# GNN stack on one core: setup reordered over three queues, and the dense tables scaled by a bound instead of a measured peak

**Profile.** How to read it: one execution, slowest core, us unless ns; L and a number is a source line. 1 busy time by engine, 2 the same in 40 slices (tenths; PEclk the granted TensorE clock), 3 DMA queues, 4 the chain that set the end, 5 groups by cost and what they waited for, 6 DMA issues and landing times. The chain is left out here.

```text
span 4104.7 us, 75786 instructions
## 1 busy us (share of the span) xinstructions
PE 3479.9 (85%) x27997; PEld 2004.8 (49%) x27997; DVE 2708.9 (66%) x6598; ACT 1161.5 (28%) x2306; POOL 1978.4 (48%) x1868
## 2 busy tenths in 40 slices
PE   2676776599999997899999999468899998999995
PEld 1455555345445453455555555234555555555553
DVE  6999998222231212788878878425898787787785
ACT  1555555000110000344444444115222222222221
POOL 0000000582000000678777777317577777777775
PEclk7999999789989997999999999676999998989997
DMA  5334333873506338323322322478422222222222
GB/s 169 59 59 80 66 59 83 331 260 142 220 32 271 127 148 313 88 63 66 63 59 60 62 59 55 115 308 307 110 49 52 43 47 42 43 47 43 43 48 32
DMA packets 482432, 443.66 MB, mean 108 GB/s; under 512 B 370419, under 2 KB 420077, under 8 KB 470793
## 3 DMA queue, kind: packets, MB, share of 16 engines
q1 hardware_dynamic: 393632, 393.20, 31.3%
q0 software_dynamic: 55200, 28.45, 6.2%
q10 hardware_dynamic: 33226, 17.08, 1.5%
HBM read 344.31 MB, written 95.88 MB: 107 GB/s over the span
## 5 line engine op out<-in xcount | busy, mean ns | idle before, releaser
L1503 POOL DMA_INDIRECT rows<-typed_table,ring x640 | 741.8, 1159 | 204.5 <-issue 194.8
L1189 PE MATMUL L_ps<-ring,L_T 128*128 128x448 fp8e4 (+1 forms) x4802 | 693.0, 397 | 79.1 <-DMA ring<-adj 62.0
L1874 PE MATMUL l_ps_g<-ring,h_part 128*128 128x512 f16 (+1 forms) x2436 | 618.5, 388 | 0.0
L1844 POOL DMA_INDIRECT ring<-typed_table,l_idxA x432 | 479.7, 1110 | 163.8 <-issue 128.6
L493 PE MATMUL cells<-keys,lows 128*128 128x294 f16 (+4 forms) x2744 | 385.9, 284 | 198.2 <-DVE keys L469 181.1
L1189 PEld LDWEIGHTS L_ps<-ring,L_T 128*128 128x128 f16 (+1 forms) x4802 | 338.5, 107 | 422.5 <-issue 75.1
L1844 POOL DMA_INDIRECT l_rows<-typed_table,l_idxA x400 | 443.5, 1109 | 121.9 <-issue 120.4
L1196 DVE SCALAR_TENSOR_TENSOR L_Y<-L_ps,L_scale,dinvB 128x448 f32<-128x448 f32 x98 | 66.9, 684 | 625.3 <-PE L_ps L1189 625.3
L469 DVE TENSOR_SCALAR keys<-iotaC,recs 128x294 f16<-128x294 f16 (+4 forms) x1960 | 462.3, 313 | 0.0
L493 PEld LDWEIGHTS cells<-keys,lows 128*128 128x128 f16 x2744 | 285.0, 141 | 297.4 <-DVE keys L469 287.6
L1531 ACT ACTIVATE sel<-ps_g 128x512 f16<-128x512 f32 x488 | 291.4, 597 | 444.6 <-PE ps_g L1526 444.6
(11 more groups left out here) (272 smaller groups left out, 4382.2 us busy)
## 6 DMA issues: line engine op xcount, KB each, us to landing
ring<-adj SPq DMA_DIRECT2D x71, 2744.0 KB, 10.7
adj<-ring SPq DMA_DIRECT2D x14, 2744.0 KB, 8.7
typed_table<-ring SPq DMA_DIRECT2D x49, 765.0 KB, 5.1
krow<-src_div_mod_rows SPq DMA_DIRECT2D x122, 256.0 KB
l_krow<-src_div_mod_rows SPq DMA_DIRECT2D x87, 256.0 KB
l_trow<-type_row SPq DMA_DIRECT2D x98, 180.0 KB
klast<-last_keys SPq DMA_DIRECT2D x122, 128.0 KB
attr<-in_he POOLq DMA_DIRECT2D x25, 512.0 KB, 8.7
```

What stands on the lines that cost most here:

```text
L1189: ins = pe.matmul(bank[at:at + rows, 0:CH], d["T"][:, k, 0:rows], ring[r][:, k, :], start=n < side, stop=n >= NT - side, tile_position=(0, ...
L1503: r_tok_[g] = r_in[b].by(pool.indirect_dma_start(rows[b][:, j, :], None, t1_dram, bass.IndirectOffsetOnAxis(ap=idxA[:, k * SUP + j:k * SUP ...
L1844: rt_tok[g] = r_in[b].by(pool.indirect_dma_start(table_rows[b][:, j, 0:RC], None, t3_dram, bass.IndirectOffsetOnAxis(ap=idxA[:, k * SUP + ...
L1874: ins = pe.matmul(ps_g[p][:, 0:HE], parts[p][0:m, j, :], hot[b][0:m, j, h * HE:(h + 1) * HE], start=j == 0, stop=j == GJ - 1)
```

**Starting point.**

| | before |
|---|---|
| device time, median of 3 (lowest to highest) | 4104.95 us (4104.19 to 4108.06) |
| profiled execution: its own time, span in the trace | 4110.41 us, 4104.7 us |
| granted TensorE clock, mean of the span (share of full speed) | 0.912 |
| busy: PE, DVE, ACT, POOL | 85%, 66%, 28%, 48% |
| pass matmuls against the ring (L1189) | x4802, 693.0 us busy |
| idle of PE just before them, and its largest part | 79.1 us, of it 62.0 us for DMA ring<-adj |

**Computes.**

```python
h = jnp.maximum(_layernorm(x, axis=-1), 0.0)
x = x + _L0_gnn_ref(h, edge_index, ...)   # 6 gcn_conv, dense layers between the third and the fourth, tanh
h = jnp.maximum(_layernorm(x, axis=-1), 0.0)
x = x + _L1_gnn_ref(h, src, dst, edge_type_8, ...)
h = jnp.maximum(_layernorm(x, axis=-1), 0.0)
x = x + _L2_gnn_ref(h, edge_index, L2_gnn_W, L2_gnn_b)   # 1 gcn_conv
h = jnp.maximum(_layernorm(x, axis=-1), 0.0)
x = x + _L3_gnn_ref(h, edge_attr_16, ..., src, dst, edge_type_90)

def gcn_conv(x, src, dst, W, b, n):
    h = x @ W
    deg = jnp.zeros((n,), x.dtype).at[dst].add(1.0) + 1.0
    dinv = jax.lax.rsqrt(deg)
    norm = dinv[src] * dinv[dst]
    agg = jax.ops.segment_sum(h[src] * norm[:, None], dst, num_segments=n)
    agg = agg + h * (dinv * dinv)[:, None]
    return agg + b
```

**Patch.** It does these things. Setup: the edge arrays are loaded in another order over three queues (SP, ACT, GpSimd), three casts go to ScalarE, the two order checks become one fused compare-and-count pass each, and the wait for the weights moves behind the checks. The zeroing of the two sum tables in DRAM moves from setup into the build stage, onto the GpSimd queue. `growth_limits` is new in setup: from the absolute weights it works out, for each pass, how much the next table can exceed the present one. Passes: the scale of the next table is found while the first two chunks of the present pass run, from the peak of the present table and that bound; each group of rows is split as soon as it is made, into the other of two table buffers; and the first groups' matmuls of the next pass are put between the last stages of the present one. The first table of layers 0 and 2 is scaled by a constant and is made in two large pieces.

```diff
+TINY, HUGE = 2.0 ** -100, 2.0 ** 100
+H_TOP = 4.0
 NEVER = -1.0e6
 KK = 8
 STACKS = -(-NT // KK)
+GROUPS = NT // TG
...
-    load(act, dstI[:, :], t["dst_pm"])
-    load(act, nextI[:, :], t["dst_next"])
-    load(act, srcI[:, :], t["src_pm"])
-    load(act, t8I[:, :], t["t8_pm"])
-    load(act, t90I[:, :], t["t90_pm"])
-    load(act, type3I[:, :], t["type_90"].rearrange("o (p k) -> (o p) k", p=P))
-    load(act, baseI[:, :], t["dst_base"].to_broadcast([P, SG]))
+    s_dsts.by(act.dma_start(dstI[:, :], t["dst_pm"]), 16)
+    s_dsts.by(act.dma_start(nextI[:, :], t["dst_next"]), 16)
+    s_dsts.by(act.dma_start(baseI[:, :], t["dst_base"].to_broadcast([P, SG])), 16)
+    dsts_in = s_dsts.by(sp.dma_start(type3I[:, :], t["type_90"].rearrange("o (p k) -> (o p) k", p=P)), 16)
     load(act, X[:, :, :], t["x"].rearrange("(t p) f -> p t f", p=P))
     loaded = load(act, W[:, :], t["wpack"])
...
-    need(sp, step(pool, pool.memset(zf[:, :], 0.0)))
-    s_sums = Counted(nc, "sums_zeroed")
-    for m, parts in ((m1_dram, 2), (m3_dram, 2)):
-        for m in m.rearrange("n s c -> (n s c)").rearrange("(h p k) -> h p k", h=parts, p=P):
-            sums_zeroed = s_sums.by(sp.dma_start(m, zf[:, :]), 16)
+    s_typed = Counted(nc, "typed_loaded")
+    s_typed.by(pool.dma_start(srcI[:, :], t["src_pm"]), 16)
+    s_typed.by(pool.dma_start(t90I[:, :], t["t90_pm"]), 16)
+    typed_in = s_typed.by(pool.dma_start(t8I[:, :], t["t8_pm"]), 16)
...
-    step(dve, dve.tensor_scalar(key2I[:, :], slin[:, :], 3, None, ALU.logical_shift_right))
-    step(dve, dve.tensor_scalar(key1I[:, :], slin[:, :], KK - 1, None, ALU.bitwise_and))
-    link(dve, dve.tensor_scalar(slin[:, :], slin[:, :], P - 1, None, ALU.bitwise_and))
-    step(dve, dve.tensor_copy(rec[:, :, 0], slin[:, :]))
+    link(dve, dve.tensor_scalar(slo[:, :], slin[:, :], P - 1, None, ALU.bitwise_and))
+    step(dve, dve.tensor_copy(rec[:, :, 0], slo[:, :]))
...
-    need(dve, loaded, p_ready)
-    step(dve, dve.tensor_copy(key2[:, :], key2I[:, :]))
-    step(dve, dve.tensor_copy(key1[:, :], key1I[:, :]))
-    step(dve, dve.tensor_copy(type3[:, :], type3I[:, :]))
+    step(dve, dve.tensor_scalar(key2I[:, :], slin[:, :], 3, None, ALU.logical_shift_right))
+    need(act, dsts_in, step(dve, dve.tensor_scalar(key1I[:, :], slin[:, :], KK - 1, None, ALU.bitwise_and)))
+    step(act, act.activation(type3[:, :], type3I[:, :], ACT.Copy))
+    step(act, act.activation(key2[:, :], key2I[:, :], ACT.Copy))
+    need(dve, typed_in)
     step(dve, dve.scalar_tensor_tensor(t90I[:, :], srcI[:, :], float(R90), t90I[:, :], ALU.mult, ALU.add))
-    need(sp, step(dve, dve.scalar_tensor_tensor(t8I[:, :], srcI[:, :], float(R8), t8I[:, :], ALU.mult, ALU.add)))
+    rows_made = step(dve, dve.scalar_tensor_tensor(t8I[:, :], srcI[:, :], float(R8), t8I[:, :], ALU.mult, ALU.add))
+    need(sp, rows_made, step(act, act.activation(key1[:, :], key1I[:, :], ACT.Copy)))
...
-    link(dve, dve.tensor_tensor(gap[:, :], nextI[:, :], dstI[:, :], ALU.subtract))
-    link(dve, dve.tensor_reduce(bad[:, 0:1], gap[:, :], AX.X, ALU.min))
-    link(dve, dve.tensor_tensor(gap[:, 0:ET - 1], dstI[:, 1:ET], dstI[:, 0:ET - 1], ALU.subtract))
-    link(dve, dve.tensor_reduce(bad[:, 1:2], gap[:, 0:ET - 1], AX.X, ALU.min))
+    step(dve, dve.scalar_tensor_tensor(gap[:, :], nextI[:, :], 0.0, dstI[:, :], ALU.add, ALU.is_lt, accum_out=bad[:, 0:1]))
+    step(dve, dve.scalar_tensor_tensor(shi[:, 0:ET - 1].bitcast(F32), dstI[:, 1:ET], -1.0, dstI[:, 0:ET - 1], ALU.add, ALU.is_lt, accum_out=bad[:, 1:2]))
...
-    h_tok = norm(loaded)
...
+    def growth_limits():
...
+        link(dve, dve.scalar_tensor_tensor(absW[:, :], W[:, c0:c1], -1.0, W[:, c0:c1], ALU.mult, ALU.max))
+        link(dve, dve.scalar_tensor_tensor(absB[:, :], W[:, b0:b1], -1.0, W[:, b0:b1], ALU.mult, ALU.max))
+        link(dve, dve.scalar_tensor_tensor(absL[:, 0:32], latent_w, -1.0, latent_w, ALU.mult, ALU.max))
+        link(dve, dve.scalar_tensor_tensor(absL[:, 32:33], latent_b, -1.0, latent_b, ALU.mult, ALU.max))
...
+        pe.matmul(flag[0:P, 0:2], size("enc1", 64), vecs[0:64, 0, :], start=True, stop=True)
+        pe.matmul(flag[0:P, 2:4], size("dec0", 64), vecs[0:64, 0, :], start=True, stop=True)
+        need(dve, step(pe, pe.matmul(flag[0:32, 4:6], size("lat0", 64), vecs[0:64, 1, :], start=True, stop=True)))
...
+        at = 8
+        for name, rows, v, Fo in (("enc2", P, 3, 64), ("dfc1", 32, 6, 64), ("dec1", P, 4, 64), ("dec2", 64, 2, F)):
+            for z in range(2):
+                pe.matmul(flag[0:1, at:at + Fo], vecs[0:rows, v, z:z + 1], size(name, rows), start=True, stop=True)
+                at += Fo
+        need(dve, step(pe, pe.matmul(flag[0:1, at:at + 64], vecs[0:F, 0, 0:1], size("enc0", F), start=True, stop=True)))
+        step(dve, dve.tensor_reduce(growth[:, 0:1], flag[0:1, at:at + 64], AX.X, ALU.max))
+        step(dve, dve.tensor_reduce(growth[:, 1:2], w("enc0_row")[:, 0:64], AX.X, ALU.max, apply_absolute_value=True))
+        step(dve, dve.tensor_reduce(growth[:, 2:8], flag[0:1, 8:8 + 6 * 64].rearrange("p (v f) -> p v f", f=64), AX.X, ALU.max))
...
+    growth_limits()
     rel_back = s_load.by(act.dma_start(relO[:, :], rel_dram.rearrange("a r c -> (a r c)").rearrange("(r k) -> r k", k=256)), 16)
+    h_tok = norm(loaded)
     need(dve, rel_back)
     split_matrix(emb, relT[0:R8, :], w("emb"))
     link(dve, dve.tensor_copy(relT[:, :].rearrange("r (o i) -> r o i", i=F), relO[:, :].rearrange("r (i o) -> r o i", o=F)))
     split_matrix(rel, relO[:, :], relT[:, :])
-    need(sp, recs, sums_zeroed, keys_stored)
+    need(sp, recs, keys_stored)
...
+    need(pool, step(pool, pool.memset(zf[:, :], 0.0)))
+    s_sums = Counted(nc, "sums_zeroed")
+    for m, parts in ((m1_dram, 2), (m3_dram, 2)):
+        for m in m.rearrange("n s c -> (n s c)").rearrange("(h p k) -> h p k", h=parts, p=P):
+            sums_zeroed = s_sums.by(pool.dma_start(m, zf[:, :]), 16)
...
+    need(sp, sums_zeroed)
...
-                T=sb(s, f"{name}_T", [P, NT, 2 * 64], F16),
-                tmp=sb(s, f"{name}_tmp", [P, NT, 64]),
-                peak=sb(s, f"{name}_peak", [P, NT // TG + 1]),
+                T=[sb(s, f"{name}_T{i}", [P, NT, 2 * 64], F16) for i in range(2)],
+                tmp=[sb(s, f"{name}_tmp{i}", [P, TG * 64]) for i in range(2)],
+                peak=sb(s, f"{name}_peak", [P, GROUPS + 1]),
                 top=sb(s, f"{name}_top", [1, 4]),
-                scale=sb(s, f"{name}_scale", [P, 2]),
+                scale=[sb(s, f"{name}_scale{i}", [P, 2]) for i in range(2)],
+                parts=[{}, {}],
+                tables=0,
...
+        def split_values(d, q, tiles, Fo, values, ready):
+            scale, n = d["scale"][q], (tiles.stop - tiles.start) * Fo
+            v = values[:, 0:n].rearrange("p (t f) -> p t f", f=Fo)
+            hi, lo = (d["T"][q][:, tiles, p * Fo:(p + 1) * Fo] for p in range(2))
+            need(act, ready, d["scaled"])
+            hi_tok = step(act, act.activation(hi, v, ACT.Copy, scale=scale[:, 0:1]))
+            return hi_tok, lambda: step(dve, dve.scalar_tensor_tensor(lo, v, scale[:, 0:1], hi, ALU.mult, ALU.subtract))
+        def split_rows(d, q, g, Fo, src, toks, leaky, measured):
+            values = d["tmp"][d["tables"] % 2]
+            d["tables"] += 1
+            tmp = values[:, 0:TG * Fo].rearrange("p (t f) -> p t f", f=Fo)
             need(dve, *toks)
-            tok = link(dve, dve.tensor_tensor(tmp, src, over(dinvN[:, g * TG:(g + 1) * TG], Fo), ALU.mult))
+            tok = ready = link(dve, dve.tensor_tensor(tmp, src, over(dinvN[:, g * TG:(g + 1) * TG], Fo), ALU.mult))
             if leaky:
-                link(dve, dve.scalar_tensor_tensor(tmp, tmp, SLOPE, tmp, ALU.mult, ALU.max))
-            step(dve, dve.tensor_reduce(peak[:, g:g + 1], tmp, AX.XY, ALU.max, apply_absolute_value=True))
+                ready = link(dve, dve.scalar_tensor_tensor(tmp, tmp, SLOPE, tmp, ALU.mult, ALU.max))
+            hi_tok, low_parts = split_values(d, q, slice(g * TG, (g + 1) * TG), Fo, values, ready)
+            if measured:
+                step(dve, dve.tensor_reduce(d["peak"][:, g:g + 1], tmp, AX.XY, ALU.max, apply_absolute_value=True))
+            need(dve, hi_tok)
+            d["parts"][q][g] = [hi_tok, low_parts()]
             return tok
...
+        def bound_next_table(d, p):
+            peak, top, ps, G = d["peak"], d["top"], d["small"], GROUPS
+            g1, g0 = growth[:, 2 * p:2 * p + 1], growth[:, 2 * p + 1:2 * p + 2]
+            if p:
+                need(dve, (done[dve].sem, done[dve].n))
+                need(pe, link(dve, dve.tensor_reduce(peak[:, G:G + 1], peak[:, 0:G], AX.X, ALU.max)))
+                need(dve, step(pe, pe.transpose(ps[0:1, 0:P], peak[:, G:G + 1], I128[:, :])))
+                link(dve, dve.tensor_reduce(top[:, 0:1], ps[0:1, 0:P], AX.X, ALU.max))
+            else:
+                link(dve, dve.memset(top[:, 0:1], H_TOP))
```

(139 more changed lines are left out.)

48 lines of the change are left out of this document (14 added, 34 removed).

**Outcome.** Change in run time: -1.3%.

The kernel after takes 4051.07 us (median of 6 runs, 4047.37 to 4055.82), against 4105.99 us before (6 runs, 4103.92 to 4108.06): a ratio of 0.9868 with a 95% interval of 0.9855 to 0.9881, or 54.9 us less. In a second comparison the same two kernels gave 4041.23 and 4106.41 us, a ratio of 0.9834 (0.9799 to 0.9869). The profiled execution of after took 4044.98 us by its own time and has a span of 4039.9 us.

What follows compares the result with a forecast made beforehand. Stages follow each other, so a stage's saving stays unless an engine gives it back. Setup -8, build +1, heads -10 and joints -47 sum to -64 us, rounded to -62: 4043 us, range 4020 to 4066.

Steps and rivals of the forecast that it cites:

- Setup: Setup stage: checks stop waiting for weights, casts leave DVE, zeroing leaves the loads; net of new bounds, -8 us.
- given back in build: Start of build: the zeroing moved there may cost 1 or 2 us; counted as +1 in the sum.
- Heads of the first tables: Layers 0 and 2, first multiplication to first matmul: 7.5 us falls to about 2.5; together -10 us.
- the loads, for which both passes wait next, start earlier by the same time: Layers 0 and 2: both passes then wait for chunks, but their loads start earlier by as much as the heads save.
- Short joints: Four short joints between passes: tail overlaps with the next pass's matmuls; -8 us each.
- the joint with five stages: Joint lasting 26.75 us, whose matmuls would need about 11 at the fast level: -16.5 us.
- The new wait for the peak: At the start of most passes: a new wait of about 1.2 us for the peak.
- The way to the other side: Four wide passes: unpausing TensorE gets the lower clock; 56 chunks losing 2.6 us each, +146 us, about 4187; slower had 0.03.

Runs made afterwards that it cites:

- the setup part alone: Kernel before with only reordered loads, casts on ScalarE, counting checks, later weight wait and zeroing in build; no bounds, old passes: 4093.75 us, ratio 0.9958.

**Why the prediction was right.**

The forecast was 4043 us (4020 to 4066), 62 us less than before; measured were 54.9 us less, and 65.2 us less in a second comparison. The main cause is the one it named: TensorE hardly stops between the passes of layer 0 any more, and so keeps its full clock in most of these stretches. Layer 0 went from 907.8 to 864.2 us, 43.6 us less. With the dense part of the change alone (bounds, early scale, two tables, overlap), setup and zeroing left as they were, the kernel took 47.8 us less than before (ratio 0.9895, 0.9869 to 0.9921), with layer 0 again 47.8 us shorter in its trace.

That the total came so close is in part luck. In the traces of before and after, the stages that the change touches gave 50.5 us, where the terms of the forecast come to 64 us. The other 14.3 us of that pair of traces lie in layers whose code did not change.

Point by point:

- **Setup, forecast -8 us, with 1 or 2 us given back in build.** Setup ended 11.0 us earlier (67.62 us after 78.65), so the gain was larger than forecast. Build gave back 7.8 us, and 5.4 us in a second execution of the same kernel, where the sum had 1: this term was mis-sized. Of the 7.8 us, 4.0 are at the start: the zeroing transfers now run beside the first record loads, and DVE turns to the second batch of records 14.7 us after the start of build instead of 10.7. With the zeroing issued some 50 us later it was 11.0 us, and with the zeroing back in setup 10.6, at no cost to setup. The other 3.8 us are the last matmuls of build, which ran at a granted clock of 0.50 instead of 1.00 and 0.95: 49 of them took 5.03 us instead of 2.63, and 14 more 3.14 instead of 1.75. This is not the zeroing's: the 49 took 4.19 us also with setup and zeroing left as before, and 2.63 with the setup part alone. They were slow (3.95 to 5.03 us) in all six traces with the dense part and in neither of the two without it, though the code of build knows nothing of it; why is open.
- **Heads of the first tables, forecast -10 us.** The time from the first multiplication to the first matmul shrank somewhat more than forecast, from 7.50 to 1.95 us in layer 0 and from 7.22 to 1.95 in layer 2. The step that failed is the assumption that the loads, for which both passes wait next, start earlier by the same time. The first chunk load of layer 0 is queued behind four copies of keys; its chunk is used 31.95 us after the start of the layer, 32.8 us before the change. TensorE's wait for it grew from 10.51 to 15.11 us, so 4.6 of the 5.55 us were lost at that point. In layer 2 it is no load of a chunk: TensorE waits for VectorE at the third chunk, 9.78 us instead of 4.91, and of 5.3 us 1.4 are left. The pass of layer 2 became 3.7 us shorter all the same, and layer 0 gave 4.8 us outside its joints; what gave the rest of both was not tested.
- **Short joints, forecast -8 us each.** A joint is the stretch between two passes, a chunk one of the 14 column blocks of a pass. Measured between like points of neighbouring passes: -9.2 us for the first (from the start of the last chunk of one pass to the first feature matmul of the next), -7.9 and -7.7 for the ones before and behind the joint with five stages, -4.1 for the one into the last pass. There the granted clock hardly rose, 0.76 after 0.73, while at the joint from pass 1 to 2 it rose from 0.83 to 1.00. The new wait for the peak is 0.97 us, forecast 1.2. Of the 9.7 us of a short joint before, the forecast counted about 2.5 as matmuls; the trace has 3.7, as the small ones for peak and scale belong to them, and these fell away too.
- **The joint with five stages, forecast -16.5 us.** Measured -9.9 us, the largest error of the sum. The joint itself gave -12.2 us (from 47.32 us to 35.10), because the overlapped tail still ran partly at the lower clock: seven pass matmuls took 2.79 us twice, where 1.49 is the full level, and the granted clock over the joint was 0.88, not 1.00. The other 2.3 us went in the body of the pass before it, where four chunks instead of three ran slow. All five joints together gave 38.8 us. The forecast said some 47, though its own terms, four times 8 and 16.5, make 48.5.
- **The way to the other side, unbroken work at the lower clock.** It did not happen where the matmuls are wide. In the three other passes whose tables fill 128 columns, every full chunk took 9.43 or 9.44 us, with a granted clock of 1.00 over the joint from pass 1 to 2 (counted from 0) that had 0.83 before. The page "TensorE: Matmul & The Clock Gate" of the Trainium skill, section "Part 1: The HAM clock gate", puts the half rate down to recent idleness and the full rate to sustained activity; at the joint from pass 1 to 2 the traces agree. In the pass and the joint with five stages the clock fell without a pause, which idleness does not explain; the last section shows it.

With no overlap but the early scale kept, layer 0 took 17.1 us more than after. So of the 44 us 17 come from filling the tail. The other 27 come from knowing the scale before the table is complete, from splitting each group of rows as it is made, and from the shorter start of the first table, which no run separates.

What the total hides: in the trace of after, 14.3 of the 65 us lie in layers 1 and 3, whose code did not change. Layer 1 took 1013.6, 1013.1 and 1017.9 us in the three kernels that lack one or both parts of the change, and 1003.8 to 1009.9 us in the five traces with both parts. Its length goes with the mean time of the 640 gathers that GpSimd issues there (1159, 1161 and 1168 ns in the first three, 1148 to 1158 in the five). With one trace of each kernel, and two of after, it is open whether that is chance or a side effect.

**What to carry to other kernels.**

Where a stage must know the maximum of a whole table before it can scale it, a bound from the previous maximum and the weights takes the barrier away: the table can be converted as it is made and the next matmuls can start at once. Here that saved the pause and the clock that the pause cost: at one joint 5.0 us of idle time and 3.0 us of slower matmuls. Look at what a freed engine waits for next, as a load that is queued behind something else, or other work that stands ahead in the order of another engine, eats the head start. A transfer moved out of one stage competes in the stage that gets it: move it where no first load is waited for.

**What the hardware showed that was not expected.**

The clock can fall while TensorE has no pause. In the pass of after that runs into the joint with five stages, the stretches before, in and after a run of matmuls that use 1 or 32 of the 128 rows. The columns are the stretch, its length, busy time and count of PE, PEld, DVE, ACT and POOL, then the granted clock as a share of full speed, DMA share and GB/s:

```profile
1042.60:1050.56 7.96, 7.96 (x35) 3.05 (x34) 1.40 (x3) 1.25 (x2) 0.00 (x0) 1.00 0.41 141
1050.56:1054.11 3.55, 3.55 (x17) 3.05 (x16) 1.13 (x2) 0.62 (x1) 0.00 (x0) 0.67 1.00 433
1054.11:1065.67 11.56, 11.56 (x50) 5.33 (x49) 2.55 (x4) 0.67 (x1) 0.00 (x0) 0.81 0.18 74
1068.30:1077.67 9.37, 9.37 (x50) 4.71 (x49) 1.12 (x2) 0.62 (x1) 0.00 (x0) 1.00 0.59 253
```

TensorE is busy for all of every stretch (3.55 of 3.55 us in the second), yet the granted clock goes from 1.00 to 0.67, and the chunk that follows takes 11.63 us instead of 9.44. The full chunks of this pass without such a run ahead take 9.43 or 9.44 us. All seven slow chunks in the middle of this pass, three before and four after, come right behind such a run; one run of the kind in before was not followed by a slow chunk. Row matmuls that use 128 rows, in the passes before and after it, were never followed by one in these two traces. A busy DMA is not the reason, though its share is 1.00 in the row above: at the last of the four runs of after it is 0.03, and the chunk behind it takes 11.05 us. That the narrow matmuls are the reason is inferred from this order; no run changed them alone.

The second thing: a fill by GpSimd slows the copies of DVE beside it. The first ten copies of build took 4.25 us in all five traces in which GpSimd fills the zeros at that moment, and 3.00 or 3.01 us in the three in which it does so in setup. With the zeroing issued later, and then with it back in setup:

```profile
68.10 1.43 POOL L635 MEMSET zf<- 128x1600 f32 x1 [63.23 <-POOLq L433]
68.14 4.25 DVE L495 COPY iotaQ<-iotaC 128x128 f16<-128x128 f16 x10 [0.39 <-PEq L433]
```

```profile
67.11 3.00 DVE L500 COPY iotaQ<-iotaC 128x128 f16<-128x128 f16 x10 [0.39 <-PEq L439]
```

In the first of the two the transfers come some 50 us later, so it is the fill and not the transfers. Most of the 1.25 us was hidden here, as DVE then waited 0.56 us for records instead of 1.40.

The third is how much the total of one kernel moves: the kernel after took from 4034.64 to 4055.82 us over the two comparisons, while its layer 0 repeated within 0.6 us. A gain of 4 us in one stage can be shown in a trace here, and not in the total.
